# FFN weights cast to bf16 in DRAM ahead of use, FFN activations loaded two blocks ahead, and one normalization moved from VectorE to ScalarE

### What does this kernel compute?

```python
# GAU-like attention, per sequence
normed = layernorm(x) * norm_g + norm_b
hv = silu(normed @ W_h + b_h); v, gate = hv[..., :2048], hv[..., 2048:]
qk = silu(normed @ W_qk + b_qk)
quad_q, lin_q, quad_k, lin_k = (qk * qk_gamma[h] + qk_beta[h] for h in range(4))
attn = relu(quad_q @ quad_k.T / 256 + rel_pos_bias) ** 2      # in groups of 256 tokens
out = gate * (attn @ v + lin_q @ (lin_k.T @ v / 4096))
x = layernorm(x + (out @ W_o + b_o + x))
# FFN
x = layernorm(x + relu(x @ W1 + b1) @ W2 + b2)
```

### What was edited?

- W1 and W2 are cast from f32 to bf16 copies in DRAM by 64 transfers, two after each tile of stage 1, on GpSimd's queue. W1 is then loaded from its copy by ScalarE's queue ahead of the first gate loads, W2 from its copy by SyncE's queue.
- In stage 3 the activations of blocks 0 and 1 are loaded at the start, and those of block Ti+2 as soon as the first GEMM of block Ti is done, no longer after the stores of the block before.
- In stage 2 the f32 normalized tile `x2f` is computed and stored by ScalarE two tiles later, no longer by VectorE and SyncE at once.
- VectorE adds the bias (even tiles) or squares the attention (odd tiles) before the four gate products, no longer after them.
- Some setup buffers move to the other side of the on-chip memory, and waits follow the new order.

```diff
+    w1bf_sp = nc.dram_tensor("w1bf_sp", [DM, 4096], BF16, kind="Internal").ap()
+    w2bf_sp = nc.dram_tensor("w2bf_sp", [4096, DM], BF16, kind="Internal").ap()
...
-            wge(sync, "c_x2f", tau + 1)
-            D["x2o"].issue(sync, x2_sp[tau * 128:(tau + 1) * 128, :],
-                           T["x2f"][:, (tau % 2) * DM:(tau % 2 + 1) * DM])
...
-        for Ti in range(NS):
-            wge(sync, "c_w1mm", 32 * (Ti - 1))
+        wge(sync, "c_x2bf", NT)
+        def load_xfm(Ti):
...
+        load_xfm(0)
+        if NS > 1:
+            load_xfm(1)
+        sync.wait_ge(S["sPC2"], 16 * 32)
...
+        for g in range(4):
+            if g >= 1:
+                sync.wait_ge(S["sW2"], 16 * g)
+            sync.dma_start(
+                out=bass.AP(T["w2"][:].tensor, g * 8 * DM, [[32 * DM, 128], [DM, 8], [1, DM]]),
+                in_=ap2(w2bf_sp, g * 8 * 128 * DM, [[DM, 128], [128 * DM, 8], [1, DM]]),
+            ).then_inc(S["sW2"], 16)
+        for Ti in range(NS):
+            if Ti + 2 < NS:
+                wge(sync, "c_w1mm", 32 * (Ti + 1))
+                load_xfm(Ti + 2)
...
+        def precast(k):
+            if k < 32:
+                i = npc[0]; npc[0] += 1
+                if i >= 4 and i % 4 == 0:
+                    gp.wait_ge(S["sPC1"], 16 * i)
+                gp.dma_start(out=ap2(w1bf_sp, k * 32 * 4096, [[4096, 32], [1, 4096]]),
+                             in_=ap2(w1_h, k * 32 * 4096, [[4096, 32], [1, 4096]])
+                             ).then_inc(S["sPC1"], 16)
...
         for t in range(NT):
             wge(gp, "c_heads", t + 1)
...
+            for k in range(t * 64 // NT, (t + 1) * 64 // NT):
+                precast(k)
...
         def p2_gatedT(u):
             wge(tn, "c_gated", 4 * u + 4)
+            wge(tn, "c_pre2", u)
...
         wge(tn, "c_xfmev", 2 * NT)
-        wge(tn, "c_x2f", NT)
+        wge(tn, "c_x2bf", NT)
...
+        sc.wait_ge(S["sPC1"], 16 * 32)
+        wge(sc, "c_hvmm", 8 * NT)
+        wge(sc, "c_lkvmm", NT)
+        for c in range(DC):
+            if c == 4:
+                sc.wait_ge(S["sW1"], 64)
+            sc.dma_start(
+                out=bass.AP(T["w1"][:].tensor, c * 4096, [[DC * 4096, 128], [1, 4096]]),
+                in_=ap2(w1bf_sp, c * 128 * 4096, [[4096, 128], [1, 4096]]),
+            ).then_inc(S["sW1"], 16)
         for k in range(min(3, 2 * NT)):
             load_gate_half(k)
...
+        def p2_x2f(u):
+            if not (0 <= u < NT):
+                return
+            wge(sc, "c_v2b", u + 1)
+            D["x2o"].wait(sc, u - 2)
+            sc.activation(T["x2f"][:, (u % 2) * DM:(u % 2 + 1) * DM],
+                          T["pre2"][:, (u % 2) * DM:(u % 2 + 1) * DM],
+                          AF.Identity, bias=T["nms"][:, u:u + 1],
+                          scale=T["s_all"][:, u:u + 1]).then_inc(S["c_x2f"], 1)
+            wge(sc, "c_x2f", u + 1)
+            D["x2o"].issue(sc, x2_sp[u * 128:(u + 1) * 128, :],
+                           T["x2f"][:, (u % 2) * DM:(u % 2 + 1) * DM])
...
+            p2_x2f(tau - 2)
             p2_ln2(tau - 1)
...
             wge(ve, "c_x2bf", u - 1)
+            wge(ve, "c_x2f", u - 1)
...
-            D["x2o"].wait(ve, u - 2)
-            ve.tensor_scalar(T["x2f"][:, (u % 2) * DM:(u % 2 + 1) * DM],
-                             T["pre2"][:, (u % 2) * DM:(u % 2 + 1) * DM],
-                             T["nmu"][:, u:u + 1], T["s_all"][:, u:u + 1],
-                             ALU.add, ALU.mult).then_inc(S["c_x2f"], 1)
...
             if tau % 2 == 0:
-                p2_gated(tau)
                 p2_simb(g + 1)
             else:
-                p2_gated(tau)
                 p2_attnT(g + 1)
+            p2_gated(tau)
             p2_pre2ln(tau - 1)
```

More of the change, by code:

```diff
@@ L166, in build_program @@
     alloc(es_p0, "rel", [NB, 1], F32)
-    alloc(es_p0, "hank", [128, 512], F32)
-    alloc(es_p0, "r4", [128, 4], F32)
     alloc(es_p0, "ng_tm", [DC, 128], F32)
@@ L174, in build_program @@
     alloc(es_p0, "id32", [32, 32], F32)
-    alloc(es_p0, "ng_fm", [128, DC], F32)
     alloc(es_p0, "nb_fm", [128, DC], F32)
-    alloc(es_p0, "nb_bf", [128, DC], BF16)
-    alloc(es_p0, "bh_f32", [1, 2 * HID], F32)
     alloc(es_p0, "brow_qk", [1, QKD], F32)
@@ L185, in build_program @@
     alloc(es_p0, "b2_f32", [1, DM], F32)
+    es_p0r = contextlib.ExitStack()
+    alloc(es_p0r, "bh_f32", [1, 2 * HID], F32, side="right")
+    alloc(es_p0r, "r4", [128, 4], F32, side="right")
+    alloc(es_p0r, "hank", [128, 512], F32, side="right")
+    alloc(es_p0r, "nb_bf", [128, DC], BF16, side="right")
+    alloc(es_p0r, "ng_fm", [128, DC], F32, side="right")
     es_p0.close()
+    es_p0r.close()
     es_p1 = contextlib.ExitStack()
@@ L237, in build_program @@
     semnames = [
-        "sQK", "sWo", "sW1", "sW2", "sPar", "sPar2", "sRel",
+        "sQK", "sWo", "sW1", "sW2", "sPar", "sPar2", "sRel", "sPC1", "sPC2",
         "c0t", "c0v", "c0s",
@@ L420, in emit_sync @@
                     xfm_sp[t, :, :])
+        load_xfm(0)
+        if NS > 1:
+            load_xfm(1)
+        sync.wait_ge(S["sPC2"], 16 * 32)
+        wge(sync, "c_x2bf", NT)
+        D["g2"].wait_upto(sync, 2 * NT - 1)
+        D["v2"].wait_upto(sync, NT - 1)
+        D["x2"].wait_upto(sync, NT - 1)
+        D["qq2"].wait_upto(sync, NG - 1)
+        D["qk2"].wait_upto(sync, NG - 1)
+        D["lq2"].wait_upto(sync, NT - 1)
+        for g in range(4):
[9 more added lines that the diff above has]
+                load_xfm(Ti + 2)
             for tt in range(4):
@@ L478, in emit_gpsimd @@
             return
+        npc = [0, 0]
+        def precast(k):
[6 more added lines that the diff above has]
+                             ).then_inc(S["sPC1"], 16)
+            else:
+                c = k - 32
+                i = npc[1]; npc[1] += 1
+                if i >= 4 and i % 4 == 0:
+                    gp.wait_ge(S["sPC2"], 16 * i)
+                gp.dma_start(out=ap2(w2bf_sp, c * 128 * DM, [[DM, 128], [1, DM]]),
+                             in_=ap2(w2_h, c * 128 * DM, [[DM, 128], [1, DM]])
+                             ).then_inc(S["sPC2"], 16)
         for t in range(NT):
@@ L929, in emit_scalar @@
         p2_ln2(NT - 1)
+        p2_x2f(NT - 2)
         _emit_xfmev(sc, NT - 2)
         _emit_xfmev(sc, NT - 1)
+        p2_x2f(NT - 1)
         if phases < 3:
```

### What does the profiler show before the change?

The page is one execution under the profiler, slowest core; times in us unless marked ns, Lnnn a source line. Parts: engine busy times, 40 slices in busy tenths (PEclk is TensorE's granted clock), DMA queues, the critical chain, the costliest instruction groups (busy, mean ns, idle before and its releaser), DMA issues.

```text
span 2793.1 us, 27584 instructions; the slowest of 8 cores (2764.0 to 2793.1 us)
## 1 busy us (share of the span) xinstructions
PE 2098.7 (75%) x9498; PEld 878.3 (31%) x9498; DVE 564.3 (20%) x1159; ACT 694.5 (25%) x1160; POOL 70.5 (3%) x125
## 2 busy tenths in 40 slices
PE   0288888888888077777777749797878787878888
PEld 0133333333333033333333313333333333333333
DVE  0412222221111034343443410102020202020202
ACT  0133333333322022222222212121213131313131
POOL 1000000000000000000000000000000000000000
PEclk9789999999999587777878779898989899999999
DMA  9522222222121944444444353202020202010101
GB/s 144 120 82 87 95 94 96 95 94 79 66 72 72 168 157 152 140 150 152 135 157 138 127 113 67 73 0 76 1 76 1 76 1 66 10 56 21 52 24 46
DMA packets 123121, 239.45 MB, mean 86 GB/s; under 512 B 56590, under 2 KB 65095, under 8 KB 121961
## 3 DMA queue, kind: packets, MB, share of 16 engines
q1 hardware_dynamic: 80090, 129.42, 14.4%
q10 hardware_dynamic: 23040, 75.51, 8.1%
q0 software_dynamic: 19856, 32.78, 7.3%
HBM read 171.86 MB, written 95.42 MB: 96 GB/s over the span
## 4 chain that ended last, share of the span: by engine, by line
PE 69%; ACT 8%; DVE 7%; DMA 6%; issue 6%; another core or an unknown queue 2%; DVEq 1%; SPq 0%; ACTq 0%
PE E L597 17%; PE E L737 17%; PE E L754 16%; PE E L705 11%; PE E L594 3%; DMA xfm<-xfm_sp 3%; ACT gfm L903 2%; ACT h L940 2%; DVE sums L1160 1%; DVE gtm L1141 1%; PE E L702 1%; PE E L616 1%; DMA qkk<-qkk_sp 1%; DMA lq<-lq_sp 1%
## 5 line engine op out<-in xcount | busy, mean ns | idle before, releaser
L737 PE MATMUL E<-xfm,w 128*128 128x512 bf16 x2048 | 469.5, 389 | 198.9 <-DMA xfm<-xfm_sp 146.9
L597 PE MATMUL E<-wh,nfm 128*128 128x512 bf16 x2048 | 524.7, 402 | 0.0
L754 PE MATMUL E<-w,h 128*128 128x512 bf16 x2048 | 453.2, 379 | 0.0
L737 PEld LDWEIGHTS E<-xfm,w 128*128 128x128 bf16 x2048 | 200.0, 100 | 468.2 <-issue 251.5
L705 PE MATMUL E<-wo,gfm 128*128 128x512 bf16 x1024 | 298.2, 457 | 0.0
L940 ACT ACTIVATE h<-E,b_fm 128x512 bf16<-128x512 f32 x256 | 175.9, 687 | 453.1 <-PE E L737 453.1
L754 PEld LDWEIGHTS E<-w,h 128*128 128x128 bf16 x2048 | 195.2, 98 | 241.2 <-issue 14.6
L597 PEld LDWEIGHTS E<-wh,nfm 128*128 128x128 bf16 x2048 | 187.3, 102 | 265.7 <-issue 101.2
L1199 DVE TENSOR_TENSOR pre<-E,x2r 128x1024 f32<-128x1024 f32 x32 | 39.2, 1224 | 997.4 <-PE E L754 997.4
L705 PEld LDWEIGHTS E<-wo,gfm 128*128 128x128 bf16 x1024 | 110.7, 113 | 177.2 <-issue 109.2
L687 PE MATMUL E<-ident,gtm 128*128 128x128 bf16 x512 | 50.8, 245 | 143.5 <-ACT gfm L903 76.1
(11 more groups left out here) (110 smaller groups left out, 1106.4 us busy)
## 6 DMA issues: line engine op xcount, KB each, us to landing
g_sp<-gt ACTq DMA_DIRECT2D x64, 512.0 KB, 3.6
g<-g_sp ACTq DMA_DIRECT2D x64, 512.0 KB, 5.4
xt<-x SPq DMA_DIRECT2D x32, 512.0 KB, 4.5
v_sp<-vt SPq DMA_DIRECT2D x32, 512.0 KB, 3.3
v<-v_sp SPq DMA_DIRECT2D x32, 512.0 KB, 5.9
x2t<-x SPq DMA_DIRECT2D x32, 512.0 KB, 3.4
x_sp<-x2f SPq DMA_DIRECT2D x32, 512.0 KB, 2.9
x2r<-x_sp SPq DMA_DIRECT2D x32, 512.0 KB, 4.4
```

Source lines behind the costliest of these rows:

```text
L597: mm = tn.matmul(pslc, T["nfm"][:, sl2 + c * 128:sl2 + (c + 1) * 128], T["wh"][:, c * 2 * HID + s * 512:c * 2 * HID + (s + 1) * 512], star ...
L737: mm = tn.matmul(ps, T["w1"][:, dc * 4096 + ci * 128:dc * 4096 + (ci + 1) * 128], T["xfm3"][:, (Ti % 2) * 4 * DM + dc * 512:(Ti % 2) * 4 * ...
L754: mm = tn.matmul(ps, T["h1"][:, ci * 512 + tt * 128:ci * 512 + (tt + 1) * 128], T["w2"][:, ci * DM + h * 512:ci * DM + (h + 1) * 512], sta ...
```

### How long did it take before?

| what | us |
|---|---|
| median of 3 runs (2787.89 to 2793.63) | 2792.09 |
| profiled execution | 2794.69 |
| its span on the slowest core (others from 2764.0) | 2793.1 |
| TensorE matmul busy (75%) | 2098.7 |
| ScalarE busy | 694.5 |
| VectorE busy | 564.3 |

### What was predicted before the run?

It took each of three stages to end by what TensorE does or waits for, and counted the waits removed: 115, 46, 20 and 9 us, 190 in sum, so 2602, rounded to 2605 us; range 2560 to 2650.

### Did it help?

Faster: a run takes 7.1% less time than it did.

The changed kernel takes 2597.24 us (median of 8 runs, 2594.11 to 2601.09), before 2794.44 us (median of 8). The ratio is 0.929, 95% interval 0.9268 to 0.9311: faster by 7.1%. The profiled execution has a span of 2600.1 us on its slowest core, which is core 1 in both profiles.

A forecast was written before the change was run, and what follows sets the result against it.

The forecast's parts named there:

- The handovers: Last stage, between 512-token blocks: loading two blocks ahead removes the load wait and cold matmuls, about 17 us each, 115 together.
- The middle stage: Even tiles: VectorE's swap and the removed normalization start the bias addition some 2.9 us earlier, 16 times, 46 us.
- the normalization: Middle stage: 0.81 us taken off VectorE ahead of the bias addition, moved into ScalarE's idle time during the output projection.
- The clock: Shorter waits may also keep TensorE's clock higher; nothing was counted for it.
- The entries: Starts of middle and last stage: bf16 copies of W1 and W2 halve the bytes read, saving 20 and 9 us.
- The caveat of the forecast: Entry to the middle stage: the gate loads now queue behind W1; the gain was still taken as 20 us.
- The casts in the first stage: First stage, DMA share 0.25: the weight casts move into it and were charged nothing.
- the strongest way to a slower end: First stage: 64 casts over 12 us each stall VectorE and TensorE; 16 us each adds 260 us; slower, chance 0.03.

### Why was the prediction right?

The kernel fell from 2794.44 to 2597.24 us, ratio 0.929 (0.9268 to 0.9311); 2605 us with 2560 to 2650 had been forecast. The main cause is the order of the loads in the last stage: with only the FFN activations loaded two blocks ahead, ahead of the stores of the block before, the old kernel took 2671.03 us, ratio 0.9553 (0.9526 to 0.958), which is 124 of the 197 us. Its last stage went from 1127.1 to 1004.4 us (mean of the cores), and the stages and entries before it stayed within 1 us. That the sum of the terms is so near is in part luck: one missed by 7 us to the one side, others by 2 to 4 us to the other, and these in part cancelled.

- *The handovers (forecast 115 us, measured 122.1).* The reasoning held: TensorE stood still for some 17 us between two 512-token blocks (17.09 at the first handover) because the load of the next block was queued behind the stores of this one, though its buffer was free. The forecast took off this wait and the 2.58 us by which the next 32 matmuls ran slower, and kept 3 us of waiting for ScalarE in place of 0.93; the trace shows 1.97. By its own rows that is 17.6 us at each of seven handovers, 123 together; it wrote about 17 and 115, so the miss of 7 us is its arithmetic. The measured gain comes out by rows of core 1: the wait for the load fell from 146.9 to 15.7 us with the entry (25.0 and 15.7 of these), so 121.9 at the handovers; the wait for the evictions grew by 7.4; the matmuls, less often at the slow clock, took 9.4 us less. That makes 123.9, and the stage became 125.0 us shorter on that core.
- *The middle stage (forecast 46 us, measured 41.6).* TensorE's transposes waited for a chain that began with VectorE's bias addition, queued behind four gate products. That was the cause: with only VectorE's order changed the middle stage went from 639.3 to 594.1 us, 45.2 less. The weak part of this term is the normalization: its 0.81 us, taken off VectorE, were to count in every even tile, some 13 us, and the whole kernel shows at most some 4. Moving it alone gave 0.9994 (0.9977 to 1.0011); with it put back into the changed kernel the mean span of the cores was 2588.4 to 2593.0 us in three executions, against 2584.6 to 2588.9 in nine. The wait it saves is real: on core 1 TensorE is idle for 130 us of the middle stage, and for 141 with the pass put back. But its matmuls then take 467 us instead of 459.50, at a granted clock of 0.81 instead of 0.84, and the store from ScalarE lengthens the entry to the last stage: 23.3 us, or 19.3 with the pass put back.
- *The clock (forecast: nothing).* With the order alone it rose in the middle stage of core 1 from 0.79 to 0.86; of the 47.5 us that this stage lost there, 31.8 were waiting and 15.7 shorter matmul time. In the changed kernel it stands at 0.81, and the matmuls take what they took before (467.1 us against 465.7), so there the forecast of nothing came out. The Trainium skill, "TensorE: Matmul & The Clock Gate", section "What's actually happening", says that recent activity of the array sets its clock. The trace agrees in the last stage, where the long waits went and the granted share rose from 0.94 to 0.99. In the middle stage the changed kernel has fewer waits than the order alone and a lower share, 0.81 against 0.86; no run shows why.
- *The entries (forecast 20 and 9 us, measured 22.0 and 6.8).* Loading bf16 copies shortened both: with the f32 loads put back the changed kernel took 2636.25 us, its entries 83.5 and 34.8 us in place of 58.3 and 23.3. The reason forecast was half the bytes to read. At the middle stage's entry that fits: a W1 transfer of the same 1 MB on chip landed in 10.3 us in the median instead of 21.5. At the last stage's entry the rows show another: W2, once issued by GpSimd between the activation loads, now stands behind them in SyncE's queue and starts at 1599.64 us, after the last load of the first block has landed (1594.19), and that load took 5.04 us instead of 15.06. Bytes, queue and order changed together, and no run separates them. The Trainium skill, "DMA: Bandwidth & Descriptors", section "SWDGE vs HWDGE vs iDMA", says that only a transfer issued from GpSimd can cast. The traces agree as far as they go: GpSimd issues every casting transfer in them, and no run tries another queue. So the early cast is also what lets SyncE and ScalarE issue the weight loads. The caveat of the forecast came true: the gate loads queue behind W1, and ScalarE's first relu waits 42.51 us.
- *The casts in the first stage (forecast: free).* They were: 752.6 us against 753.6. A transfer landed in 4.9 us in the median, so the strongest way to a slower end that the forecast named, casts of over 12 us each that hold up the stores queued behind them, did not arise.

Setup was 3.2 us longer. With the early loads alone, which leave setup and casts as they were, it was longer still (154.0 us against 148.7), so this is not put down to the change.

The four parts, made one at a time, sum to the whole within a few us: 123.9 us for the early loads, 40.5 for VectorE's order, 2.3 for the moved normalization (nothing within its interval), 32.7 for the casts (a single run), 199 together against 197.

### What carries over to other kernels?

Look in the trace for a load whose buffer is long free but which is issued after a store that waits for the last result: SyncE's queue issued in program order, and moving the load ahead of the stores cost nothing and gave 63% of this gain. An instruction order on an engine that is only 40% busy (250.32 us of 624 in the middle stage) can still set the pace, if the busiest engine waits for what stands second in line. A shorter wait is not yet a shorter stage: here the moved pass took 11 us off TensorE's waits, its matmuls took 8 us longer at a lower clock, and 3 us were left.

### What did the runs show of the hardware?

On core 1 of the changed kernel the short wait of 1.97 us at the handovers was followed by matmuls at the slow clock at some of them and at full speed at others. The chain that ended last in the changed kernel (start us, us, what), the 32 matmuls behind that wait at four handovers:

```profile
1728.74 8.77 PE E L752 x32
...
1854.09 7.08 PE E L752 x32
...
1977.74 8.77 PE E L752 x32
...
2103.08 7.08 PE E L752 x32
```

Three of the seven took 8.77 us, four 7.08, behind a wait of the same length; in the slower ones some eight of the 32 matmuls start 0.43 us apart, the others 0.22. In the middle stage, too, a shorter wait did not always mean faster matmuls. TensorE's timeline in one even tile each, the changed kernel (the tile whose transposes wait 1.21 us) and then the kernel with VectorE's order alone:

```profile
1372.25 6.55 PE L720 MATMUL E<-wo,gfm 128*128 128x512 bf16 x16
```

```profile
1349.02 1.07 PE L688 MATMUL E<-ident,gtm 128*128 128x128 bf16 x8 [2.07 <-ACT gfm L904]
...
1351.54 5.56 PE L706 MATMUL E<-wo,gfm 128*128 128x512 bf16 x16
```

After the shorter wait of 1.21 us the 16 matmuls took 6.55 us, after 2.07 us they took 5.56. In these tiles the wait that the moved normalization saved was given back; what decides it was not tried.
